# A token copy directly behind the second tile's statistics, and six idle matmuls ahead of the first query projection

### What is the reference?

```python
def layernorm(x):                       # over the last axis, eps 1e-5, no weights
    return (x - mean(x)) / sqrt(var(x) + eps)

# x: (4, 256, 512) float32
x = x + 0.5 * ffn(layernorm(x))         # 4-bit weights, 512 -> 2*1376 -> 512, silu(gate) * up
x = x + attn(layernorm(x), Wqkv, Wo)    # 32 query heads of 16, one key and value head, ALiBi, causal
x = x + 0.5 * ffn(layernorm(x))         # the same weights again

def attn(h, Wqkv, Wo):
    q, k, v = split(h @ Wqkv)           # 512 + 16 + 16 columns
    scores = q @ k.T * 16 ** -0.5 + alibi, causal
    return (softmax(scores) @ v) @ Wo
```

### Which lines change?

In VectorE's order the copy of the first tile's transposed tokens (`tokens(0)`) comes directly behind the statistics of the second tile, ahead of their aggregation. The centring of the second tile now comes ahead of the instruction that hands its variance to ScalarE. On TensorE six idle matmuls, whose result nobody reads, stand between the first tile's transposes and the first query projection. They write bank 5, which the second query projection later starts afresh.

```diff
             def centre(n):
                 moments(n, acc[n][:, :])
+                if n == 1:
+                    tokens(0)
                 st.wait()
                 st.did(nc.vector.bn_aggr(mv[:, n, :], stats[:, n, :]))
                 st.wait()
                 if n == 0:
                     nc.vector.tensor_scalar(nmean, mv[:, 0, 0:1], -1.0, None, ALU.mult).then_inc(mean_ok, 1)
+                else:
+                    nc.vector.tensor_scalar(xc[:, 1, :], acc[1][:, :], mv[:, 1, 0:1], None, ALU.subtract).then_inc(xc_second, 1)
                 nc.vector.tensor_scalar(nwt[:, 0, n:n + 1], mv[:, n, 1:2], EPS, -0.5, ALU.add, ALU.mult).then_inc(half_ok, 1)
...
             centre(1)
-            nc.vector.tensor_scalar(xc[:, 1, :], acc[1][:, :], mv[:, 1, 0:1], None, ALU.subtract).then_inc(xc_second, 1)
-            tokens(0)
             refine(1)
...
             token_transposes(0)
+            stay_warm(6)
             project_queries(0)
             project_keys(0)
             token_transposes(1)
```

### What did one profiled run look like?

The page is one execution under the profiler, slowest core; times in us unless marked ns, Lnnn a source line. Parts: engine busy times, 40 slices in busy tenths (PEclk is TensorE's granted clock), DMA queues, the critical chain, the costliest instruction groups (busy, mean ns, idle before and its releaser), DMA issues.

```text
span 144.1 us, 2749 instructions; the slowest of 8 cores (140.0 to 144.1 us)
## 1 busy us (share of the span) xinstructions
PE 133.3 (92%) x1050; PEld 111.3 (77%) x1050; DVE 95.8 (66%) x201; ACT 60.4 (42%) x124; POOL 48.8 (34%) x56
## 2 busy tenths in 40 slices
PE   7888999597999999999997699999999999999992
PEld 2445979577999999999975699977756388889992
DVE  6799878999999897787636513798836640230212
ACT  4254554234564265254363615856565103111200
POOL 8132602997797767637550000022500000000000
PEclk9999999999999999999999758999999999999999
DMA  4839980046676677420756970000000000000002
GB/s 108 189 77 235 234 253 8 11 134 146 150 120 100 144 134 136 103 89 2 188 173 157 200 234 0 0 0 5 5 0 5 0 0 0 5 0 0 0 0 73
DMA packets 6951, 12.30 MB, mean 85 GB/s; under 512 B 927, under 2 KB 2687, under 8 KB 6915
## 3 DMA queue, kind: packets, MB, share of 16 engines
q1 hardware_dynamic: 5795, 9.18, 23.7%
q0 software_dynamic: 864, 2.82, 11.8%
q10 hardware_dynamic: 280, 0.14, 0.3%
HBM read 11.63 MB, written 0.62 MB: 85 GB/s over the span
## 4 chain that ended last, share of the span: by engine, by line
PE 78%; DVE 11%; DMA 4%; ACT 3%; issue 2%; SPq 1%
PE bank L1145 17%; PE bank L1481 11%; PE bank L1168 7%; PE bank L1509 5%; PE bank L1379 4%; DMA x<-x 4%; PE bank L1291 4%; PE bank L1113 4%; PE bank L1337 3%; PE bank L1388 3%; PE bank L1357 2%; PE bank L1151 2%; PE bank L1186 2%; PE bank L1313 2%; PE bank L1276 2%
## 5 line engine op out<-in xcount | busy, mean ns | idle before, releaser
L1145 PE MATMUL bank<-xt,w_gu 128*128 128x256 f32 (+1 forms) x240 | 31.9, 284 | 0.0
L1145 PEld LDWEIGHTS bank<-xt,w_gu 128*128 128x128 f32 (+1 forms) x240 | 30.7, 188 | 1.0 <-issue 0.5
L461 POOL TENSOR_TENSOR raw_d<-raw_d,zd 128x512 int32<-128x512 int32 (+1 forms) x11 | 14.6, 1330 | 15.8 <-DVE raw_d L810 15.8
L1168 PE MATMUL bank<-w_d,hs 128*128 128x512 f32 (+1 forms) x66 | 16.9, 394 | 0.3 <-DVE hs L831 0.3
L1481 PE MATMUL bank<-w_gu,xt 128*128 128x512 f32 (+1 forms) x72 | 16.4, 377 | 0.2 <-ACT xt L687 0.2
L465 POOL TENSOR_TENSOR w_d<-wf,w_d 128x512 fp32r<-128x512 f32 (+1 forms) x11 | 14.3, 1299 | 3.4 <-ACT w_d L567 3.4
L567 ACT CAST w_d<-wf 128x512 fp32r<-128x512 f32 (+1 forms) x11 | 6.8, 621 | 19.3 <-DVE wf L818 19.3
L1481 PEld LDWEIGHTS bank<-w_gu,xt 128*128 128x128 f32 x72 | 13.0, 188 | 2.4 <-ACT xt L687 0.5
L798 DVE TENSOR_TENSOR bank<-raw,bank 128x512 f32<-128x512 uint8 (+1 forms) x22 | 14.1, 678 | 0.7 <-PE bank L1113 0.6
L805 DVE TENSOR_TENSOR w_gu<-bank,w_gu 128x512 fp32r<-128x512 f32 (+1 forms) x22 | 13.9, 674 | 0.6
L1168 PEld LDWEIGHTS bank<-w_d,hs 128*128 128x128 f32 (+1 forms) x66 | 11.7, 188 | 2.6 <-ACT hs L579 0.6
(11 more groups left out here) (160 smaller groups left out, 221.8 us busy)
## 6 DMA issues: line engine op xcount, KB each, us to landing
raw_d<-qw_d SPq DMA_DIRECT2D x10, 256.0 KB, 4.2
qp<-query_onehots SPq DMA_DIRECT2D x2, 576.0 KB
w_at<-w_qkv SPq DMA_DIRECT2D x1, 1088.0 KB, 7.1
w_out<-w_o SPq DMA_DIRECT2D x1, 1024.0 KB, 10.1
x<-x SPq DMA_DIRECT2D x2, 256.0 KB, 4.8
raw<-qw_gu SPq DMA_DIRECT2D x2, 256.0 KB, 5.9
raw<-qw_gu SPq DMA_DIRECT2D x2, 240.0 KB, 6.8
raw<-qw_gu SPq DMA_DIRECT2D x2, 128.0 KB, 4.8
```

The source lines that it names most:

```text
L461: nc.gpsimd.tensor_tensor(q, q, zd[0:jw(j), j % NR, :], ALU.subtract).then_inc(d_q, 1)
L1145: nc.tensor.matmul(out, w_gu[:, j, a, k, g, 0:jw(j)], xt[:, b, k, :], start=(i == 0 and k == 0), stop=False)
L1168: ins = nc.tensor.matmul(acc[n][:, :], hs[0:jw(j), j % 3, a, n * P:(n + 1) * P], w_d[0:jw(j), j, b, :], start=False, stop=(j == NJ - 1 and ...
```

### How fast was the old version?

| | |
|---|---|
| median of 3 runs | 147.53 us (147.36 to 147.91) |
| the profiled execution | 145.91 us, span of its slowest core (core 5) 144.1 us |
| spans of the 8 cores | 140.0 (core 2) to 144.1 us |
| mean granted TensorE clock | 1.000 on core 2, 0.976 on the other seven |
| PE, DVE, ACT, POOL busy | 92%, 66%, 42%, 34% |
| chain that ended last | PE 78%, DVE 11%, DMA 4%, ACT 3% |

### What was predicted before the run?

It took TensorE, waiting for VectorE before the first query projection and then slowed by its clock, as the bound. Gains of 0.75 and 3.2 us make 3.95 us; 147.5 - 3.95 + 0.2 gives about 143.8 us, range 142.6 to 145.8 us.

### Faster or slower?

Change in run time: -3.6%.

The changed kernel takes 141.97 us (141.69 to 143.78) where the kernel before took 147.44 us on the same chip (147.22 to 147.91): a ratio of 0.9642, with a 95% interval of 0.9527 to 0.9757. That is 5.5 us less, where the forecast had 3.7 us less and a range whose lower end was 142.6 us. Ratios and their intervals leave out executions that ran more than 1.5% above the fastest of the same kernel, or in which one group of four cores was more than 1% longer than the other at a lower clock.

The account below looks back on a forecast made before the run.

Parts of the forecast that it names:

- the granted clock of TensorE: Behind the idle stretch before the first query projection the clock falls to 0.50; it should stay at 2.4 GHz, worth 3.2 us.
- what the clock costs on the slowest core: From first query projection to end: 63.6 us on the slowest core against 60.4 us on core 2, a gain of 3.2 us.
- the earlier start: First query projection on TensorE starts near 79.75 us instead of 80.50 us, after six idle matmuls of about 1.4 us: 0.75 us gained.
- The price of the later hand-over: ScalarE's root and table load for the second variance end about 1.1 us later; mostly hidden by TensorE's other work, 0.2 us lost.
- TensorE being left hardly any idle time: Before the first query projection TensorE hardly idles, so the clock should stay at 2.4 GHz instead of 1.2, worth 3.2 us.
- The strongest way to lose: Idle matmuls fail to hold the clock; late table load stalls the query chain 1.2 us, giving 148.0 us; chance of slower 0.02.

### Why the direction was right and the time fell out of the range

**The main cause, which the forecast named: the granted clock of TensorE.** Before, TensorE idled 2.16 us ahead of the first query projection, and behind that its granted clock fell from 1.00 to 0.50 (2.4 to 1.2 GHz) on 11 of the 16 cores of two profiled executions, in a stage in which TensorE is busy all the time. With ten idle matmuls that fill this gap, and VectorE's order as before, the kernel took 142.19 us instead of 147.2, and no profiled core's clock fell there. The projection started no sooner after the transposes in that run (2.80 to 2.82 us), so this gain of about 5 us is clock. The Trainium skill, in "TensorE: Matmul & The Clock Gate", section "What's actually happening", says that a monitor sets the array's clock by how busy TensorE has been recently; the trace agrees, the clock holding at 1.00 behind the filled gap.

**The step that failed: what the clock costs on the slowest core.** The forecast set 3.2 us for it, as 63.6 us from projection to end on the slowest core of one profiled execution, less 60.4 us on the core whose clock did not fall. It took this off 147.5 us, the median, though that profiled execution had taken only 145.9 us. The fall comes in several sizes. Read from the traces of the kernel before, a core needs 60.2 to 60.5 us from projection to end without it, about 62.0 us when it lasts 3.4 us, about 63.5 us when it lasts 6.8 us, and 65.0 us when it lasts 10.2 us. The longest was on no core of the first profile, and in a second profiled execution of the same kernel (146.71 us) it was on the slowest core. Each core falls differently, and the slowest counts: in thirteen executions timed beside the experiments (146.5 to 148.7 us) the slowest core had a mean clock of 0.965 or less, against 0.976 in the profile that the forecast read; the four executions that showed nothing below 0.976 took 145.2 to 145.9 us. So for the median execution the term should have been near 65.0 - 60.4 = 4.6 us. One trace shows the longest fall on the slowest core; that it sets the median execution is inferred from the clocks and spans of those without a trace.

**A term that was mis-sized the other way round: the earlier start.** The forecast had the projection start 0.75 us earlier, by counting six idle matmuls of 1.4 us in all from the modelled end of the transposes (78.34 us). In the changed kernel's trace the first idle matmul starts 0.50 us after the first transpose, though the row of the transposes is 0.66 us long, and the projection starts 1.29 us after that, though the row of the six is 1.46 us long. So the projection starts 1.79 us after the transposes instead of 2.82, 1.03 us earlier.

**The price of the later hand-over was right.** The second variance reaches ScalarE behind the copy and the centring, so its 1.28 us table load ends at 81.0 us, and the first query scaling starts 2.41 us after the projection instead of 1.17 us. The forecast took 0.2 us for what other work doesn't hide. Measured: the whole stretch from projection to end is 60.55 us instead of the 60.35 us of the kernel with VectorE's old order and ten idle matmuls. In the trace of the changed kernel the weight loads of the first query transposes (PEld) wait 0.23 us for the first scaled queries, while the matmuls themselves have only 0.03 us of idle time there:

```profile
82.01 0.59 PEld L1315 LDWEIGHTS bank<-ident_r,q_hl 128*72 128x72 f32 x8 [0.23 <-DVE q_hl L999]
```

That these loads are where the 0.2 us go is not shown.

With the three terms as measured, 147.4 - 4.6 - 1.03 + 0.2 gives 142.0 us, and the kernel took 141.97 us. That it agrees so closely is partly luck: with the gap filled and VectorE's old order the clock alone brought 5.0 us instead of 4.6, and the changed kernel, which starts the projection 1.03 us earlier, was only 0.2 us faster than that one.

**The idle matmuls were taken for necessary.** The forecast credited the clock to TensorE being left hardly any idle time. With the copy moved and no idle matmuls at all, 1.09 us of idle time remained, the clock stayed at 1.00 on all eight profiled cores, and the kernel took 141.71 us. With six idle matmuls and VectorE's old order, 0.87 us remained and the clock held as well. So in the profiled executions each half of the change is enough to keep the clock, and the gains don't add. It is not shown for every execution. One of the four with the copy moved and no idle matmuls took 145.41 us, with one core at 143.6 us and a mean clock of 0.976; two of the four with six idle matmuls and VectorE's old order took 144.3 us, with one core at 142.4 or 142.5 us. None of these has a trace, and a fall behind the shorter gap could fit them, as could a core that arrives late. With no idle gap left, by both changes or by ten idle matmuls, the one core that stood out was that of the profiled execution of the changed kernel, and its trace shows it late before the stage. Whether the matmuls guard against such a case stays open.

**The strongest way to lose did not come.** It was that the clock falls all the same and the later table load then costs 1.2 us. In the profiled execution of the changed kernel the clock fell behind the transposes on no core. In four more executions no core had a mean clock below 0.986 or ended later than 140.3 us; a core with a fall of 3.4 us, which costs some 1.65 us, would end at about 76.7 + 1.79 + 60.55 + 1.65 = 140.7 us at the earliest. Behind the projection the changed kernel needed 0.2 us more than with VectorE's old order, and not 1.2 us.

### What carries over to other kernels?

An idle gap of TensorE is worth more than its own length when the stage behind it is bound by TensorE: here 2.16 us of idle time cost up to 4.6 us more behind it, by a clock at half speed. Look for the work that doesn't have to stand in front of the wait, and see whether that alone shortens the gap enough before adding idle matmuls; look at every core of several executions for that, as one profiled execution can miss a fall. Price a random loss on a kernel of eight cores by the slowest core of several executions, and take it off the time of the execution whose profile was read; where the profiled time and the median differ by 1.6 us, that difference is part of the question.

### What did the runs show of the hardware that was not expected?

The falls come in steps. Up to and in the attention stage, a core of the kernel before lost by one fall 1.7 us, or two or three times that (1.70, 3.42 and 5.12 us, as the sum of 1 less the granted clock over windows of 1 us), and which core draws how much changes from one execution to the next behind the same 2.16 us gap.

A fall can also come early. In the profiled executions three to eight of the eight cores have one of 3.4 us that begins at 26 to 29 us. Ahead of it TensorE was busy for only 0.52 us from 24 to 26 us on core 0 of the changed kernel, with 1.48 us idle in one piece; core 3 idled as long there and had no fall. It costs nothing by the attention stage: the transposes start at 76.77 us on core 0 with it and at 76.88 us on core 3 without it. On core 6 of the changed kernel the fall came at 13.8 us instead, here in windows of that core:

```profile
11.00:12.00 1.00, 0.10 (x1) 0.10 (x2) 0.96 (x3) 0.00 (x0) 0.04 (x1) 1.00 0.72 165
12.00:13.00 1.00, 1.00 (x8) 0.83 (x8) 0.83 (x2) 0.41 (x1) 0.00 (x0) 1.00 0.99 236
13.00:14.00 1.00, 1.00 (x7) 0.70 (x7) 0.98 (x2) 0.34 (x2) 0.00 (x0) 0.89 1.03 262
14.00:15.00 1.00, 1.00 (x4) 0.49 (x5) 1.00 (x3) 1.00 (x3) 0.29 (x1) 0.50 1.12 231
```

The group sums of the first layer start there at 18.76 us, against 16.03 us on core 3, and the transposes at 79.60 us against 76.88: the 2.7 us are never made up, and this core alone sets the 142.0 us span. About half of them were there before the fall, as the first transposes of the first layer start at 11.90 us against 10.65; VectorE's statistics of the second input tile had waited there for the DMA of x until 7.73 us, and on core 3 they ended at 7.18 us.

The Trainium skill, in "TensorE: Matmul & The Clock Gate", section "Seeing it yourself", states that a die on which three cores run dense matmuls is held at 13/16 of the full clock. The traces here do not show it: with eight cores and TensorE busy 94% of the span, core 3 of the changed kernel has a mean granted clock of 1.000.
